# Graph network on one core: GpSimd copies the gather indices of the attention passes itself

**Profiler page.** The page is one execution under the profiler, slowest core; times in us unless marked ns, Lnnn a source line. Parts: engine busy times, 40 slices in busy tenths (PEclk is TensorE's granted clock), DMA queues, the critical chain, the costliest instruction groups (busy, mean ns, idle before and its releaser), DMA issues.

```text
span 7925.5 us, 121785 instructions
## 1 busy us (share of the span) xinstructions
PE 4905.2 (62%) x38366; PEld 3805.9 (48%) x38367; DVE 3773.2 (48%) x7105; ACT 1088.7 (14%) x1931; POOL 3494.0 (44%) x3519
## 2 busy tenths in 40 slices
PE   2898988898986777775799830444444540444443
PEld 2888888744544555552466520333333540333332
DVE  4777777503026666665322473222224873222225
ACT  0111111201002333331233210000000210000001
POOL 2000000000006777770355554777773764777773
PEclk9999999999998999997788755555555655555555
DMA  3000000000001111110000011111111001111111
GB/s 46 0 0 0 0 0 0 0 1 9 1 27 51 50 51 50 51 50 12 11 3 3 2 43 46 50 50 50 50 50 25 10 10 51 50 50 49 50 50 29
DMA packets 172094, 223.78 MB, mean 28 GB/s; under 512 B 105469, under 2 KB 126845, under 8 KB 169962
## 3 DMA queue, kind: packets, MB, share of 16 engines
q0 software_dynamic: 113360, 173.97, 9.1%
q1 hardware_dynamic: 58650, 48.65, 2.2%
HBM read 197.71 MB, written 24.65 MB: 28 GB/s over the span
## 4 chain that ended last, share of the span: by engine, by line
PE 39%; POOL 20%; issue 14%; DVE 13%; DMA 10%; ACT 3%; DVEq 2%; POOLq 0%; SPq 0%; ACTq 0%
POOL rings L453 17%; PE ps L623 15%; PE ps L632 8%; DMA rings<-tab,idx_ring 8%; PE ps L596 5%; PE ps L805 3%; PE ps L812 3%; PE ps L821 2%; DVE mem L1296 2%; DVE rings L1274 2%; PE ps L531 1%; POOL gat L453 1%; ACT mem L963 1%; ACT ps L966 1%; PE ps L557 1%
## 5 line engine op out<-in xcount | busy, mean ns | idle before, releaser
L453 POOL DMA_INDIRECT rings<-tab,idx_ring x2496 | 2518.0, 1009 | 893.0 <-issue 705.9
L596 PE MATMUL ps<-rings 128*128 128x128 f32 x3328 | 905.0, 446 | 1329.6 <-DVE rings L1274 1316.4
L596 PEld LDWEIGHTS ps<-rings 128*128 128x128 f32 x3328 | 749.8, 326 | 1484.8 <-issue 1484.8
L623 PE MATMUL ps<-rings,mem 128*128 128x128 bf16 x20800 | 1226.7, 224 | 159.1 <-ACT ps L966 142.6
L623 PEld LDWEIGHTS ps<-rings,mem 128*128 128x128 bf16 x20800 | 1213.2, 100 | 172.7 <-issue 153.2
L453 POOL DMA_INDIRECT rings<-asrc,idx_ring x780 | 744.2, 954 | 785.4 <-DVE idx_ring L1554 566.9
L1192 DVE TENSOR_SCALAR mem<-mem 128x3200 bf16<-128x3200 f16 x832 | 876.2, 1053 | 343.9 <-PE ps L623 236.7
L453 POOL DMA_INDIRECT mem<-in_ea_rows,item_i x7 | 6.6, 945 | 2222.2 <-DVEq L1339 2220.4
L1274 DVE TENSOR_TENSOR rings<-rings,mem 128x512 f32<-128x512 f32 x416 | 289.5, 696 | 1106.0 <-DMA rings<-tab,idx_ring 1106.0
L756 PE MATMUL ps<-mem,rings 128*128 128x256 f32 x1664 | 466.5, 429 | 330.8 <-DVE mem L1397 220.3
L632 PE MATMUL ps<-mem 128*128 128x512 fp8e4 (+1 forms) x3150 | 620.2, 359 | 22.5 <-ACT mem L976 13.1
(11 more groups left out here) (277 smaller groups left out, 5552.1 us busy)
## 6 DMA issues: line engine op xcount, KB each, us to landing
rings<-tab,idx_ring POOLq DMA_INDIRECT x2496
mem<-in_ea10T SPq DMA_DIRECT2D x832, 5.0 KB
rings<-asrc,idx_ring POOLq DMA_INDIRECT x780
run<-mem SPq DMA_DIRECT2D x4, 1612.0 KB, 5.2
mem<-seg_d SPq DMA_DIRECT2D x2, 3224.0 KB, 10.2
mem<-nodevec_d SPq DMA_DIRECT2D x3, 1600.0 KB, 6.8
tab<-mem SPq DMA_DIRECT2D x3, 1600.0 KB, 6.2
seg_d<-mem SPq DMA_DIRECT2D x1, 3224.0 KB, 9.1
```

Source lines behind the costliest of these rows:

```text
L453: pool.indirect_dma_start(dst, None, table, bass.IndirectOffsetOnAxis(index, 0)).then_inc(S(sem), 16)
L596: return pe.matmul(ps[:, bass.ds(place, P)], hot[:, u * P:(u + 1) * P], rows[:, u * P:(u + 1) * P], start=False, stop=False, skip_group_ch ...
L623: last = pe.matmul(ps[:, k * P:(k + 1) * P], src_hot[:, c * NP + k * P:c * NP + (k + 1) * P], dst_hot[:, c * P:(c + 1) * P], start=False, ...
```

**Old kernel.**

- median of 3 runs: 7911.69 us (7911.38 to 7921.41)
- profiled execution: 7927.31 us, its span 7925.5 us
- busy: PE, DVE, ACT, POOL: 4905.2, 3773.2, 1088.7, 3494.0 us
- indirect gathers of table rows (L453), three passes: 2496, 2518.0 us busy, mean 1009 ns
- chain that ended last: POOL L453 17% of the span, table gathers in flight 8%
- first gather of the first weighted pass starts: 4944.62 us
- last gather of the second weighted pass starts: 7807.10 us

**Reference program.**

```
def gat_conv(x, src, dst, edge_attr, W, att_src, att_dst, W_edge, att_edge, bias):
    ...
    h = (x @ W).reshape(n, HEADS, C)                       # 4 heads of 32
    ...
    alpha = jnp.exp(alpha - m[dst])                        # one weight per edge and head
    s = jax.ops.segment_sum(alpha, dst, n)
    alpha = alpha / (s[dst] + 1e-16)
    out = jax.ops.segment_sum(alpha[:, :, None] * h[src], dst, n)
    return out.reshape(n, H) + bias

g = gat_conv(h, src, dst, tw, g1...) + h
g = elu(layer_norm(clip(g), n1_w, n1_b))
g2 = gat_conv(g, src, dst, tw, g2...) + g
```

**Modification.** GpSimd gets a function of its own for the two weighted passes. Ahead of each half it waits for the products (`item_done`), copies the eight index columns, raises `idx_ready` and waits for it, then issues the eight gathers. VectorE no longer copies indices there; it keeps its wait for the products, as a plain wait.

```
+            def weighted_rows(n, table):
+
+                with pool.Fori(0, TURNS) as i:
+                    for u in range(RING):
+                        if u % HALF == 0:
+
+                            hold(pool, S("item_done"), i * RING + ((n - 1) * ITEMS_RUN + u + HALF))
+                            pool.tensor_copy(idx_ring[:, u:u + HALF],
+                                             srcI[:, bass.ds(i * RING + u, HALF)]).then_inc(S("idx_ready"), 1)
+                            hold(pool, S("idx_ready"), i * 2 + (2 * n * TURNS + u // HALF + 1))
+                        gather(rows[:, u * P:(u + 1) * P], table, idx_ring[:, u:u + 1], f"row_in{u // GROUP}")
...
-                gather_pass(1 + g, tabs[1 + g])
+                weighted_rows(1 + g, tabs[1 + g])
...
                 def heads(i, k, g):
                     if g % 2 == 0:
 
-                        hold(dve, S("item_done"), i * RING + (m * ITEMS_RUN + g * GROUP + HALF))
-                        indices(i, g * GROUP)
+                        dve.wait_ge(S("item_done"), i * RING + (m * ITEMS_RUN + g * GROUP + HALF))
                     group_heads(k, g)
```

**Outcome.** Slower: a run takes 1.3% more time than it did.

The changed kernel takes 8018.41 us (median of 4 runs, 8012.64 to 8024.8) against 7913.66 us for the kernel before: slower by 105 us, ratio 1.0131, 95% interval 1.0113 to 1.0148. The profiled execution took 8023.8 us, its span 8022.0 us, 96.5 us more than before.

The account below looks back on a forecast made before the run. GpSimd was taken to set the pace in the two weighted passes. +125 us for the copy with its wait and -62 us for fewer collisions gave net +63 us, 7975 us, range 7905 to 8050.

Parts of the forecast that it names:

- GpSimd sets the pace, and what VectorE gives up is off the path: Both weighted passes: GpSimd's gathers set the pace; VectorE's index copy of about 0.2 us, 5.7 us ahead, lies off the path.
- The wait for the products is over when GpSimd reaches it: Ahead of each half on GpSimd: the products are done, at 4958.83, before GpSimd comes to the wait.
- The copy with its wait, 0.6 us a half, +125 us: Once per half GpSimd copies 128x8 integers and waits for its own write: 0.6 us, 208 halves, +125 us.
- Over half of what gathers lose in collisions with VectorE comes back, -62 us: Gathers average 1.015 us against 0.94 undisturbed, 0.6 us a half; somewhat over half vanishes, 0.3 us a half, -62 us.
- The earlier one-hot helps: VectorE's one-hot starting 0.15 us earlier, with the added gap, moves the phase and removes collisions, together 0.3 us a half.
- The rival: Copy with wait costs 0.3 us, collisions save 0.5 us a half: 40 us faster, 7870 us; chance of over 0.2% faster 0.15.

**Why the prediction was right on the direction and the range, and too low in its sum.**

**The cause.** The kernel is slower because GpSimd, which sets the pace of both weighted passes, now waits for its own write ahead of every half of eight gathers. From the end of a half's last gather to the start of the next it was 0.30 us and is 0.99 us; 208 halves make 141 us. With the copies back on VectorE and only GpSimd's wait for the products kept, the kernel took 7910.35 us against 7903.7 (ratio 1.0007, 0.9997 to 1.0016); with two copies a half it took 8172.49 us; with the copy made one gather ahead, so that a gather lies between the write and its wait, it took 7844.78 us.

**GpSimd sets the pace, and what VectorE gives up is off the path: right.** Gathers with their 0.30 us gaps fill the passes. The prediction read from one half that VectorE's copy was 5.7 us ahead of the gather that needs it; over all halves its end is some 6 us ahead, 2.8 us at the least. Taking it away saved no wait. The two passes, first to last gather, went from 1096.1 and 1099.0 us to 1141.7 and 1147.1 us, 94 of the 96.5 us by which the profiled spans differ.

**The wait for the products is over when GpSimd reaches it: right.** With that wait alone no gap of GpSimd is above 0.3 us.

**The copy with its wait, 0.6 us a half, +125 us: right in kind, low in size, and near by luck.** It measured 0.68 us a half, 141 us, and rare long gaps of GpSimd came on top, 13.4 us a pass, 27 us in all, which no step of the prediction had: +168 us. The prediction's 0.6 was 0.14 us for the copy, 0.3 us for a gap of its own ahead of it, and the rest, about 0.16 us, for the round over the semaphore. The copy takes 0.20 us and has no gap ahead of it (0.02 us at most), and the gap behind it is 0.79 us where 0.30 stood, 0.49 us more: the gap was put too high and the wait too low, by about 0.3 us each, and the two misses cancelled. Made one gather ahead, the copy adds under 0.1 us, since it fills part of the gap that stands there anyway. Some 0.6 us is what waiting right behind the write costs. The Trainium skill, "GPSIMD Engine Reference", section 2.1, says that such a wait on the completion semaphore is needed between a GpSimd write and a GpSimd instruction that reads partitions which another of GpSimd's cores wrote, and that a write completes only when its data has landed; the 0.79 us gap behind the copy, 0.16 us without the wait between, agrees with a completion that is waited out.

**Over half of what gathers lose in collisions with VectorE comes back, -62 us: about right, -74 us.** What the gathers of both passes took above 0.94 us each fell from some 120 us to some 46. Call a gather late that took 1 us or more. In the first pass before all 167 late ones started while a two-input operation of VectorE ran, and ended 0.81 to 0.83 us after it. A gather that starts ahead of the operation, and not under the one before it, takes the usual 0.94 us. So it matters which starts first, with an edge: in both passes before, the 24 gathers that started 0.00 to 0.03 us behind an operation took 0.94 or 0.95 us and the operation 0.72 to 0.76 us in place of 0.69, while all that started 0.06 to 0.12 us behind one took 1.38 to 1.46 us. Late gathers in the first pass: 167 before, 118 in the changed kernel, 44 with the copy one gather ahead, 48 with VectorE's copy kept. The number fell less than the time, as those that stayed late in the changed kernel mostly started near the end of an operation. Two rows of the kernel before show one collision:

```profile
4971.17 0.69 DVE L1274 TENSOR_TENSOR rings<-rings,mem 128x512 f32<-128x512 f32 x1 [1.02 <-DMA rings<-tab,idx_ring]
4971.27 1.40 POOL L453 DMA_INDIRECT rings<-tab,idx_ring  x1 [0.30 <-issue]
```

VectorE ends at 4971.86, the gather at 4972.67, 0.81 us later. The Trainium skill, "SBUF — State Buffer", section "Who interferes with whom", states it as a rule: a VectorE instruction with two inputs in SBUF contends with a GpSimd instruction that reads SBUF, the ports that they share are an exclusive lock, and issue order decides who blocks. With that rule the traces agree where VectorE comes first, for a multiplication and a comparison of 128x512 f32 against gathers that read their indices from SBUF. Where the gather comes first VectorE is not held for the gather's length, and the measurement decides: VectorE's multiplication that started at 6006.68 inside the gather of 6005.92 to 6006.89 took its plain 0.69 us, and so did the operations that started 0.03 us or more behind a gather's start (0.68 to 0.70 us).

**The earlier one-hot helps: wrong.** The prediction counted VectorE's 0.15 us as part of what removes collisions. With VectorE's copy kept in its old place, so that the one-hot starts later, the gathers were shorter, 1596 us in both passes against 1617, and the kernel took 7984.41 us (ratio 1.01 against 1.0131). What was saved against the kernel before came from the added gap on GpSimd's side. Of the 21 us that the changed kernel's gathers take more than with VectorE's copy kept, some 9 are at the first one-hot of a half, which without the copy starts about together with a gather and in some halves just ahead of it, and most of the rest at the half's second one-hot.

**The sum.** +125 - 62 = +63 us was forecast, +168 - 74 = +94 us is what the passes show, and +105 us the medians. The rival, a copy with its wait for 0.3 us and nearly no collisions left, did not happen here, as the wait alone cost more than 0.3 us. It needs the wait off the path: with the copy one gather ahead the kernel ran 59 us faster than before.

**What to carry to other kernels.**

On an engine that sets the pace, a tiny operation can be priced by the wait for its own result, not by its duration (here some 0.6 us against 0.20): put work between the write and its wait, and look at the gap behind it. Handing work from an idle engine to the busy one gains nothing when the trace shows the idle engine to be ahead; here it was some 6 us ahead. Where gathers are prepared on GpSimd beside two-input operations of VectorE, look at which of the two starts first: the same 832 gathers took 844 us before and 797 us with the copy one gather ahead, with 167 and 44 late ones.

**What the runs showed of the hardware that was not expected.**

- A two-input VectorE operation of 0.69 us that starts 0.06 us before a gather costs it 0.5 us (1.44 to 1.46 us in place of 0.94); one that starts less than 0.04 us before it, or behind it, costs it nothing. With VectorE's copy of 0.17 us kept ahead of the one-hot, the first pass had 48 late gathers in place of 118.
- GpSimd's copy of 128x4 or 128x8 int32 takes 195 or 199 ns and starts within 0.02 us behind a gather, without the 0.30 us gap that stands ahead of a gather. The gather right behind it takes 0.97 or 0.98 us in place of 0.94, in all 208 halves of the changed kernel.
- In all kernels with a copy on GpSimd a long gap comes every 104 gathers of a pass, seven times, at the same gathers in both passes, with one copy a half or two: some 2.0 us, up to 2.11 us with two copies a half, and 1.39 us with the copy one gather ahead. In the kernel before and with the products' wait alone there is none. Its cause stays open; with two smaller ones a pass, 0.7 us above the usual, which are missing with the copy one gather ahead, these gaps cost 7.6 to some 13.7 us a pass.
